# Dealing the gathers of a cross network over more half groups, with a rearranged beginning

## The chip, the cores and the metric

One core of one Trainium2 chip runs the whole program in one launch. The metric is device time in microseconds: a run is one execution, and three runs of the kernel before were timed. One further execution was taken with the hardware profiler. PE is TensorE, DVE VectorE, ACT ScalarE, POOL GpSimd, SP SyncE; PEld is PE's weight load.

## The reference

A batch of 512 rows looks up one 16-wide embedding in each of 39 tables (11 of 1000 rows, 10 of 1250, 6 of 12500, 12 of 125000). Then three cross layers follow, summed over the 16 positions, and a small network of three layers on top:

```python
e = stack([tbl_f[ids[:, f]] for f in range(39)], axis=1)      # b 39 16
x0 = xk = e
for W in [f0, f1, f2]:                                        # each to 128
    z = einsum('bfd,bgd->bfgd', x0, xk).reshape(b, f * g, d)
    xk = einsum('bpd,pm->bmd', z, W); outs.append(xk)
z = concatenate(outs, axis=1).sum(-1)                         # b 384
h = concatenate([z, dense_ctx], axis=1)                       # b 400
h = relu(h @ W_top1 + b_top1); h = relu(h @ W_top2 + b_top2)
y = h @ W_top3
```

Inputs and weights are float32.

## The kernel before

The batch is cut into four chunks of 128 rows (c), a chunk into four groups of 32 rows (G runs over all 16, gi is the group in its chunk). A group has 32 x 16 = 512 columns (row, position), which are four tiles of 128. Its work is written as ten slots (s), and L is the slot in the chunk, 10 gi + s.

**Lookups.** A table's rows are fetched by POOL with an indirect DMA of 128 rows per table and chunk (`gather`, L413) into `e_next`, which has two buffers, for even and odd chunks. In chunk 0 the 21 small tables are not gathered: each lies in SBUF as a matrix, a matmul with a one-hot row (DVE makes it from the spread index) picks a piece of k rows, and DVE masks and sums the piece (`pick`). Tables of one batch share a bank of 512 columns; with k of 8 and 16 there are eight such rounds. ACT copies each result to `e_next` (L548).

**Laps.** The embeddings of a group are stored to DRAM with the features one after the other and repeated (`store_laps`, two DMAs), so that a row shifted by any number of features can be loaded. SP loads for a group the `base` (L319), the `shifted` rows in three parts (`load_part`, L328) and leftovers (`load_left`, twelve DMAs). For chunk c + 1 the laps are stored by SP at group gi = 2 of chunk c, ahead of the loads of two groups later. The scalars of a chunk are copied by ACT to `ep` (`keep_ep`, L542), stored by `store_ep` and loaded by `load_e` and `load_eblk` in other layouts.

**Layer 1** of group G + 1 is formed during group G: DVE multiplies base and shifted rows (L688), ACT rounds the product to fp32r (L489), DVE keeps the rest, PE contracts (three matmuls, high and low parts). In slot 8 ACT casts the sum x1 (`keep_x1_hi`, L507) and copies the base of the group after next to PSUM (`keep_base`, L495), which waits for its load. Group 0 is formed at the beginning on its own in plain float32 (L674, L956).

**Layer 2** is 40 units of three matmuls per group (L851 to L853), four a slot. Half of the units go to DVE, which multiplies each 128 columns by a row's scalar and adds them up (L730); the other half go to ACT, which scales them into `scaled` (L520). POOL adds the latter up (`add`, six steps per half group of five slots, two tiles each) and joins both sums after each group (L453). `scaled` is single: ACT waits for POOL's step of the half group before. The last of these waits, in slots 3 and 8, is for POOL's step 5, the end of that half group.

**Gathers.** The 39 gathers of each later chunk stand in POOL's program between the steps of the adds. `gather_plan` says which half group ("phase") issues which. 22 of chunk 1 (`EARLY`) are issued ahead of the adds.

**Layer 3 and the top** of a chunk run in slots of the chunk after it (PE L864, L872, ACT L530, L535), those of the last chunk at the end.

**The beginning on each engine.** SP issues the loads of the weights, then waits for the embeddings and stores and loads laps. POOL gathers chunk 0 (18 tables), subtracts a part of w1 (L422), gathers early ones of chunk 1. ACT casts w1 and w0, copies lookups, stores laps 1 to 3. DVE works the lookup rounds with the sum of w0 among them (L662), then low halves of w0 and w1 (L761, L767).

Of the kernel before, what the change touches and what calls it, by code (L numbers as in the profile page):

```python
# [6 lines left out]
F32 = mybir.dt.float32  # L7
# [5 lines left out]
P = 128  # L13
# [3 lines left out]
GPC = 4  # L17
# [33 lines left out]
DMA_ENGINES = 16  # L51
SMALL_K = {1000: 8, 1250: 16}
W0_AFTER = 3
W1_CUT = 20 * M
EARLY = 22
# [4 lines left out]
EP_AT = 28  # L60
# [66 lines left out]
def gather_plan():  # L127


    plan = {}  # L130
    for c in range(1, CHUNKS):
        todo = [(c, f) for f in range(F)]
        if c == 1:
            del todo[:EARLY]
            phases = range(0, 5)
        else:
            first = 2 * GPC * (c - 2) + 5
            phases = range(first, first + 2 * GPC)
        n = -(-len(todo) // len(phases))
        for i, x in enumerate(todo):  # L140
            plan.setdefault((phases[i // n], i % n), []).append(x)
    return plan


def build(nc, ids, tables, w0a_d, w0b_d, f1, f2, wt1_d, wtd_d, wt2_d, bt2_d, wt3_d, dense_t, rank_d, small_d, small_ids,
# [10 lines left out]
    with ctx:  # L156
# [3 lines left out]
        def sem(name):  # L160
            return ctx.enter_context(nc.semaphore(name))
# [70 lines left out]
        rank_in, tables_in, cut_ok, cut_f32_ok = (sem(n) for n in ("rank_in", "tables_in", "cut_ok", "cut_f32_ok"))  # L232
# [55 lines left out]

        block = ctx.enter_context(nc.Block())
# [3 lines left out]
        def _(sp):  # L293
# [4 lines left out]
            for k in per_k:  # L298
                sp.dma_start(small_tables[k], small_d[k]).then_inc(tables_in, 16)
# [5 lines left out]

            def lap_rows(G, at, dims):

                lap = et_dram[G // GPC, G % GPC]
                return bass.AP(tensor=lap.tensor, offset=lap.offset + at * COLS,
                               ap=[[n * COLS, size] for n, size in dims[:-1]] + [[1, dims[-1] * COLS]])  # L310
# [10 lines left out]

            def load_part(G, h):

                t0, t1 = PARTS[h]
                sp.wait_ge(et_stored[G % GPC], 32 * (G // GPC + 1))
                if G > 0:
                    sp.wait_ge(pairs_ok, KT * (G - 1) + t1)
                sp.dma_start(shifted[0:MAIN, t0:t1, :].rearrange("p t n -> p (t n)"),  # L328
                             lap_rows(G, t0, [(1, F), (FULL, KPT), t1 - t0])).then_inc(shifted_in[h], 16)
                sp.dma_start(shifted[MAIN:P, t0:t1, :].rearrange("p t n -> p (t n)"),  # L330
                             lap_rows(G, FULL * KPT + t0, [(1, SPARE), t1 - t0])).then_inc(shifted_in[h], 16)
# [31 lines left out]
            for h in range(len(PARTS)):  # L363
                load_part(0, h)
            load_left(0)
            load_part(1, 0)
            load_part(1, 1)
            load_base(1)
            load_part(1, 2)
# [9 lines left out]
            for G in range(GROUPS):  # L379
# [5 lines left out]
                if G + 2 < GROUPS:  # L385
                    load_base(G + 2)
                    for h in range(len(PARTS)):
                        load_part(G + 2, h)
                    load_left(G + 2)
# [11 lines left out]
        def _(pool):  # L401
# [16 lines left out]
            for f in others:  # L418
                gather(0, f)

            pool.wait_ge(w1h_ok, 2)
            nc.gpsimd.tensor_tensor(w1l[:, W1_CUT:], w1_raw[:, W1_CUT:], w1h[:, W1_CUT:].bitcast(F32),  # L422
                                    ALU.subtract).then_inc(w1l_ok, 1)
# [48 lines left out]
        def _(act):  # L472
# [87 lines left out]
            store_laps(act, 0, 2)  # L560
            store_laps(act, 0, 3)
# [39 lines left out]
        def _(dve):  # L601
# [152 lines left out]
            def keep_y(c):  # L754
# [4 lines left out]

            dve.wait_ge(w0h_ok, 1)  # L760
# [58 lines left out]
        def _(pe):  # L819
# [252 lines left out]
```

## Time and profile before

| | us |
|---|---|
| three runs | 680.87, 679.90, 683.12 |
| median | 680.87 |
| the profiled execution | 682.58 |
| its span | 680.8 |
| mean granted clock of TensorE | 0.975 |

Busy in the span: PE 637.9 us, DVE 537.3, ACT 483.8, POOL 555.1. The times of the rows are counted from the start of the span. The busy time of PE is that of pipelined matmuls and holds short waits, so a PE that is nearly always busy can still be paced by another engine.

### The profile page before, as it was taken

How to read it: one execution, taken by the hardware profiler on the slowest of the kernel's cores; microseconds unless marked ns; L12 is line 12 of the kernel's file. 1: busy time of each engine (PE TensorE's matmuls, PEld its weight loads, DVE VectorE, ACT ScalarE, POOL GpSimd, SP SyncE). 2: the span in 40 equal slices, each digit the busy share in tenths (PEclk: the TensorE clock that was granted, in tenths of full speed). 3: DMA queues.
4: the chain of work that ended last, by engine and by line, in shares of the span. 5: the costliest groups of instructions: out<-in, count | busy, mean ns of one | idle time of the engine just before them, and what ended most of it. 6: DMA issues, size and time to landing. Idle time of an engine off the chain costs nothing.

```text
span 680.8 us, 11242 instructions
## 1 busy us (share of the span) xinstructions
PE 637.9 (94%) x2951; PEld 511.8 (75%) x2951; DVE 537.3 (79%) x1526; ACT 483.8 (71%) x1530; POOL 555.1 (82%) x538
## 2 busy tenths in 40 slices
PE   5539999999999999979999999999999999999977
PEld 5316878777778888867777888886777888887757
DVE  3937999998798888885789888888789888887550
ACT  3505888788888767657888767767888776767860
POOL 6878999999999999989789999996578666767550
PEclk9759999999999999997999999999999999999999
DMA  8297832055222321035312322025411221000000
GB/s 265 53 208 188 293 90 81 16 104 150 79 67 71 62 87 38 4 64 158 98 47 72 76 81 61 5 31 156 116 59 62 77 82 57 5 2 0 1 1 0
DMA packets 70930, 53.92 MB, mean 79 GB/s; under 512 B 55201, under 2 KB 57361, under 8 KB 70530
## 3 DMA queue, kind: packets, MB, share of 16 engines
q1 hardware_dynamic: 58482, 51.07, 26.1%
q0 software_dynamic: 4320, 1.11, 1.9%
q10 hardware_dynamic: 8064, 1.02, 1.0%
q8 instruction: 23, 0.38, 0.2%
q14 instruction: 41, 0.34, 0.2%
HBM read 49.90 MB, written 3.28 MB: 78 GB/s over the span
## 4 chain that ended last, share of the span: by engine, by line
POOL 46%; PE 39%; issue 5%; SPq 3%; ACT 3%; DMA 3%; DVE 1%; POOLq 0%; ACTq 0%; DVEq 0%
POOL scaled L439 17%; POOL e_next L413 16%; PE l_ps L851 9%; PE l_ps L853 9%; PE l_ps L852 9%; POOL scaled L441 6%; PE l_ps L864 4%; POOL scaled L443 3%; PE l_ps L872 3%; ACT scaled L520 2%; POOL xp L446 2%; POOL xd L453 2%; SPq L271 1%; PE l_ps L829 1%; PE l_ps L830 1%
## 5 line engine op out<-in xcount | busy, mean ns | idle before, releaser
L520 ACT ACTIVATE scaled<-l_ps,e_bd 128x128 f32<-128x128 f32 x1280 | 348.8, 385 | 98.4 <-PE l_ps L853 95.7
L730 DVE SCALAR_TENSOR_TENSOR xd<-l_ps,e_bd,xd 128x128 f32<-128x128 f32 x1152 | 332.0, 344 | 74.5 <-PE l_ps L853 69.6
L439 POOL TENSOR_TENSOR scaled<-scaled 128x512 f32<-128x512 f32 x192 | 244.0, 1295 | 58.3 <-ACT scaled L520 57.4
L851 PE MATMUL l_ps<-w1h,x1h 128*128 128x512 f32 (+1 forms) x640 | 281.1, 439 | 7.2 <-ACT scaled L520 5.5
L853 PE MATMUL l_ps<-w1h,x1l 128*128 128x512 f32 (+1 forms) x640 | 250.3, 391 | 0.0
L852 PE MATMUL l_ps<-w1l,x1h 128*128 128x512 f32 (+1 forms) x640 | 250.3, 391 | 0.0
L413 POOL DMA_INDIRECT e_next<-in_tbl,idx_all x135 | 134.3, 995 | 28.3 <-issue 16.0
L851 PEld LDWEIGHTS l_ps<-w1h,x1h 128*128 128x128 f32 x640 | 121.3, 190 | 45.4 <-ACT scaled L520 10.1
L853 PEld LDWEIGHTS l_ps<-w1h,x1l 128*128 128x128 f32 x640 | 120.8, 189 | 26.1
L852 PEld LDWEIGHTS l_ps<-w1l,x1h 128*128 128x128 f32 x640 | 121.6, 190 | 20.7
L441 POOL TENSOR_TENSOR scaled<-scaled 128x512 f32<-128x512 f32 x63 | 80.1, 1298 | 13.5 <-ACT scaled L520 13.2
L688 DVE TENSOR_TENSOR pair_ps<-base_ps,shifted 128x512 f32<-128x512 f32 (+1 forms) x105 | 73.3, 698 | 3.1
L489 ACT CAST ph<-pair_ps 128x512 fp32r<-128x512 f32 (+1 forms) x105 | 67.6, 644 | 3.0 <-DVE pair_ps L688 2.5
L696 DVE TENSOR_TENSOR pl<-pair_ps,ph 128x512 fp32r<-128x512 f32 x90 | 61.2, 680 | 0.0
L872 PEld LDWEIGHTS l_ps<-gs,w 128*128 128x128 f32 x312 | 53.6, 193 | 10.0
L530 ACT COPY gs<-l_ps 128x320 f32<-128x320 f32 x62 | 47.2, 763 | 19.4 <-PE l_ps L864 19.2
L872 PE MATMUL l_ps<-gs,w 128*128 128x128 f32 x312 | 54.4, 276 | 0.0
L864 PE MATMUL l_ps<-eblk,xd 128*128 128x320 f32 x124 | 44.2, 439 | 4.1 <-DVE xd L738 3.1
L443 POOL TENSOR_TENSOR scaled<-scaled 128x256 f32<-128x256 f32 x63 | 45.7, 751 | 0.4
L726 DVE TENSOR_SCALAR xd<-l_ps,e_bd 128x128 f32<-128x128 f32 x64 | 22.4, 349 | 19.4 <-PE l_ps L853 19.3
L829 PE MATMUL l_ps<-ph,w0h 128*128 128x512 f32 x90 | 36.5, 405 | 0.0
L831 PE MATMUL l_ps<-ph,w0l 128*128 128x512 f32 x90 | 35.5, 395 | 0.0
(80 smaller groups left out, 410.8 us busy)
## 6 DMA issues: line engine op xcount, KB each, us to landing
shifted<-et_dram SPq DMA_DIRECT2D x48, 468.0 KB
base<-et_dram SPq DMA_DIRECT2D x16, 234.0 KB
base<-et_dram SPq DMA_DIRECT2D x92, 40.0 KB
shifted<-et_dram SPq DMA_DIRECT2D x92, 40.0 KB
gs<-in_f SPq DMA_DIRECT2D x1, 2496.0 KB, 15.2
w<-in_f SPq DMA_DIRECT2D x1, 2496.0 KB, 9.5
e_next<-in_tbl,idx_all POOLq DMA_INDIRECT x135
shifted<-et_dram SPq DMA_DIRECT2D x48, 44.0 KB
```

The source lines that it names most:

```text
L413: nc.gpsimd.indirect_dma_start(out=e_next[:, c % 2, f, :], out_offset=None, in_=tables[f], in_offset=bass.IndirectOffsetOnAxis(ap=idx_all[ ...
L439: nc.gpsimd.tensor_tensor(s[step + 1], s[step], s[step + 1], ALU.add).then_inc(pool_added, 1)
L441: nc.gpsimd.tensor_tensor(s[3], s[3], s[4], ALU.add).then_inc(pool_added, 1)
L489: nc.scalar.copy(ph[0:r, n % 2, :], pair_ps[0:r, :]).then_inc(pair_hi, 1)
L520: last = nc.scalar.activation(scaled[:, 2 * ja + tt, i * M:(i + 1) * M], l2_ps[:, 2 + tt, i * M:(i + 1) * M], ACT.Copy, scale=e[:, FOFF[j] ...
L688: nc.vector.tensor_tensor(pair_ps[0:r, :], base_ps[0:r, :], shifted[0:r, t, :], ALU.mult).then_inc(pairs_ok, 1)
L730: nc.vector.scalar_tensor_tensor(out=acc, in0=y, scalar=e_col, in1=acc, op0=ALU.mult, op1=ALU.add).then_inc(fma_done, 1)
L851: nc.tensor.matmul(y, xh, w1h[:, rows], start=True, stop=False)
L852: nc.tensor.matmul(y, xh, w1l[:, rows], start=False, stop=False)
L853: nc.tensor.matmul(y, xl, w1h[:, rows], start=False, stop=True).then_inc(y_ready, 1)
L864: nc.tensor.matmul(bank[:, 0:SB8 * FG], xd[:, q // TPG, q % TPG, :], eblk[:, q, :], start=True, stop=True).then_inc(g_done, 1)
L872: mm = nc.tensor.matmul(l3_ps[:, 0:P], w2[:, f, :], gs[:, f, :], start=(f == 0), stop=(f == F - 1))
```

## The change

- `gather_plan`: the 15 gathers of chunk 1 that are not early and the 78 of chunks 2 and 3 are one list, dealt evenly over half groups 0 to 19. 24 gathers of chunk 1 are early in place of 22.
- `EP_AT`: the scalars of the next chunk are copied in slot 31 of a chunk in place of 28.
- Lookups: the tables of 1250 rows have k = 10 in place of 16, so three tables go in a round and there are seven rounds. The row of the one-hot is the index's low 7 bits and the piece the rest. PE waits for each of the two table loads on its own.
- w1's second part is subtracted by DVE in place of POOL; the sum of w0 moves on DVE behind the gathers of chunk 0, and both parts of w1 behind it. On ACT the casts of w1 move behind the copies of the lookups and that of w0 behind the first loads.
- Group 0's shifted rows: parts 0 and 2 are loaded from ACT's queue, part 1 from SP's. ACT stores laps 1 to 3 after them, after the scalars' store and load.

```diff
 DENSE = 16
-DMA_ENGINES = 16
-SMALL_K = {1000: 8, 1250: 16}
-W0_AFTER = 3
+SMALL_K = {1000: 8, 1250: 10}
+LO_SHIFT = 7
-EARLY = 22
+EARLY = 24
+GATHER_PHASES = 2 * GPC * (CHUNKS - 2) + 4
-EP_AT = 28
+EP_AT = 31
 def gather_plan():
-    plan = {}
-    for c in range(1, CHUNKS):
-        todo = [(c, f) for f in range(F)]
-        if c == 1:
-            del todo[:EARLY]
-            phases = range(0, 5)
-        else:
-            first = 2 * GPC * (c - 2) + 5
-            phases = range(first, first + 2 * GPC)
-        n = -(-len(todo) // len(phases))
-        for i, x in enumerate(todo):
-            plan.setdefault((phases[i // n], i % n), []).append(x)
+    plan, per_phase = {}, collections.Counter()
+    todo = [(1, f) for f in range(EARLY, F)] + [(c, f) for c in range(2, CHUNKS) for f in range(F)]
+    for n, x in enumerate(todo):
+        phase = n * GATHER_PHASES // len(todo)
+        plan.setdefault((phase, per_phase[phase]), []).append(x)
+        per_phase[phase] += 1
     return plan
...
             sp.wait_ge(eblk_zero, 1)
             load_base(0)
-            for h in range(len(PARTS)):
-                load_part(0, h)
+            load_part(sp, 0, 1)
             load_left(0)
...
             for f in others:
                 gather(0, f)
-            pool.wait_ge(w1h_ok, 2)
-            nc.gpsimd.tensor_tensor(w1l[:, W1_CUT:], w1_raw[:, W1_CUT:], w1h[:, W1_CUT:].bitcast(F32),
-                                    ALU.subtract).then_inc(w1l_ok, 1)
             for f in range(EARLY):
                 gather(1, f)
...
             nc.scalar.copy(eblk[:].rearrange("p q n -> p (q n)"), zeros).then_inc(eblk_zero, 1)
-            act.wait_ge(w1_in, 16)
-            nc.scalar.copy(w1h[:, 0:W1_CUT], w1_raw[:, 0:W1_CUT]).then_inc(w1h_ok, 1)
-            act.wait_ge(w0_sum, 1)
-            nc.scalar.copy(w0h[:], w0_s).then_inc(w0h_ok, 1)
-            nc.scalar.copy(w1h[:, W1_CUT:], w1_raw[:, W1_CUT:]).then_inc(w1h_ok, 1)
...
+            act.wait_ge(w1_in, 16)
+            nc.scalar.copy(w1h[:, 0:W1_CUT], w1_raw[:, 0:W1_CUT]).then_inc(w1h_ok, 1)
+            nc.scalar.copy(w1h[:, W1_CUT:], w1_raw[:, W1_CUT:]).then_inc(w1h_ok, 1)
             act.wait_ge(looked_kept, len(small))
             act.wait_ge(filled, 2)
             keep_ep(0)
-            store_laps(act, 0, 1)
+            load_part(act, 0, 0)
+            load_part(act, 0, 2)
             store_ep(act, 0)
+            act.wait_ge(w0_sum, 1)
+            nc.scalar.copy(w0h[:], w0_s).then_inc(w0h_ok, 1)
...
             load_e(act, 0)
-            store_laps(act, 0, 2)
-            store_laps(act, 0, 3)
+            for gi in range(1, GPC):
+                store_laps(act, 0, gi)
             keep_x1_hi(0)
             keep_base(1)
...
-                if b == W0_AFTER:
-                    dve.wait_ge(w0_in, 32)
-                    nc.vector.tensor_tensor(w0_s, w0_a, w0_b, ALU.add).then_inc(w0_sum, 1)
...
+            dve.wait_ge(gathered[0], gathers(0))
+            dve.wait_ge(w0_in, 32)
+            nc.vector.tensor_tensor(w0_s, w0_a, w0_b, ALU.add).then_inc(w0_sum, 1)
+            for n, cut_at in enumerate((slice(0, W1_CUT), slice(W1_CUT, F * M))):
+                dve.wait_ge(w1h_ok, n + 1)
+                nc.vector.tensor_tensor(w1l[:, cut_at], w1_raw[:, cut_at], w1h[:, cut_at].bitcast(F32),
+                                        ALU.subtract).then_inc(w1l_ok, 1)
             dve.wait_ge(w0h_ok, 1)
...
-            dve.wait_ge(w1h_ok, 1)
-            nc.vector.tensor_tensor(w1l[:, 0:W1_CUT], w1_raw[:, 0:W1_CUT], w1h[:, 0:W1_CUT].bitcast(F32),
-                                    ALU.subtract).then_inc(w1l_ok, 1)
             for t in range(KT):
                 form_first_pairs(t)
...
-            pe.wait_ge(tables_in, 16 * len(per_k))
             for b, (k, first_f, fs) in enumerate(batches):
+                if first_f == 0:
+                    pe.wait_ge(table_in[k], 16)
                 pe.wait_ge(one_hot, b + 1)
```

## Rows read from the trace of the kernel before

**Rows 1.** The page: busy us and share of each engine; granted clock in 40 slices.
```profile
PE 637.9 (94%) x2951; PEld 511.8 (75%) x2951; DVE 537.3 (79%) x1526; ACT 483.8 (71%) x1530; POOL 555.1 (82%) x538
...
PEclk9759999999999999997999999999999999999999
```

**Rows 2.** Chain of waits: shares by engine, then pieces (start us, us, what).
```profile
POOL 46%; PE 39%; issue 5%; SPq 3%; ACT 3%; DMA 3%; DVE 1%; POOLq 0%; ACTq 0%; DVEq 0%
...
294.09 2.33 DMA e_next<-in_tbl,idx_all
...
302.86 2.61 DMA base<-et_dram
```

**Rows 3.** Timeline of ACT, slot 8 copies: start us, us, instruction, [idle before <-releaser].
```profile
148.50 0.59 ACT L507 CAST x1h<-l_ps 128x512 fp32r<-128x512 f32 x1
...
222.61 0.59 ACT L507 CAST x1h<-l_ps 128x512 fp32r<-128x512 f32 x1 [0.38 <-PE l_ps L834]
...
299.23 0.59 ACT L507 CAST x1h<-l_ps 128x512 fp32r<-128x512 f32 x1 [1.04 <-PE l_ps L834]
305.50 0.59 ACT L495 COPY base_ps<-base 128x512 f32<-128x512 f32 x1 [5.68 <-DMA base<-et_dram]
...
347.07 0.59 ACT L507 CAST x1h<-l_ps 128x512 fp32r<-128x512 f32 x1
...
458.40 0.59 ACT L507 CAST x1h<-l_ps 128x512 fp32r<-128x512 f32 x1 [1.04 <-PE l_ps L834]
461.48 0.59 ACT L495 COPY base_ps<-base 128x512 f32<-128x512 f32 x1 [2.49 <-DMA base<-et_dram]
...
501.05 0.59 ACT L507 CAST x1h<-l_ps 128x512 fp32r<-128x512 f32 x1
```

**Rows 4.** Timeline of POOL, first adds of half groups 0, 1, 6, 7 and 8.
```profile
63.48 2.55 POOL L439 TENSOR_TENSOR scaled<-scaled 128x512 f32<-128x512 f32 x2
...
80.48 2.55 POOL L439 TENSOR_TENSOR scaled<-scaled 128x512 f32<-128x512 f32 x2
...
167.23 2.53 POOL L439 TENSOR_TENSOR scaled<-scaled 128x512 f32<-128x512 f32 x2
...
185.36 2.52 POOL L439 TENSOR_TENSOR scaled<-scaled 128x512 f32<-128x512 f32 x2
...
204.94 2.55 POOL L439 TENSOR_TENSOR scaled<-scaled 128x512 f32<-128x512 f32 x2
```

**Rows 5.** Timeline of all engines at the beginning: gathers beside VectorE's subtractions and sum.
```profile
20.93 0.95 POOL L413 DMA_INDIRECT e_next<-in_tbl,idx_all  x1 [0.30 <-issue]
...
22.19 2.15 POOL L413 DMA_INDIRECT e_next<-in_tbl,idx_all  x1 [0.30 <-issue]
22.42 1.09 DVE L662 TENSOR_TENSOR scaled<-scaled 128x896 f32<-128x896 f32 x1
...
26.86 5.34 POOL L422 TENSOR_TENSOR w1l<-gs,w1h 128x2432 fp32r<-128x2432 f32 x1
...
33.38 2.83 DVE L767 TENSOR_TENSOR w1l<-gs,w1h 128x2560 fp32r<-128x2560 f32 x1
...
34.16 2.85 POOL L413 DMA_INDIRECT e_next<-in_tbl,idx_all  x1 [0.30 <-issue]
```

**Rows 6.** The same timeline from the end of the lookups to layer 2.
```profile
31.89 1.26 ACT L542 COPY ep<-e_next 128x624 f32<-128x624 f32 x1
...
41.09 3.58 ACTq L270 DMA_DIRECT2D et_dram<-e_next  x1
...
44.42 1.29 DVE L674 TENSOR_TENSOR xd<-base,shifted 128x512 f32<-128x512 f32 x2 [8.22 <-DMA shifted<-et_dram]
44.70 4.05 ACTq L271 DMA_DIRECT2D et_dram<-e_next  x1
...
55.84 0.47 PE L851 MATMUL l_ps<-w1h,x1h 128*128 128x512 f32 x1 [1.50 <-DVE x1l L702]
...
61.12 2.18 ACT L520 ACTIVATE scaled<-l_ps,e_bd 128x128 f32<-128x128 f32 x8
```

More of the change, by code:

```diff
@@ L1 @@
+import collections
 from contextlib import ExitStack
@@ L231, in build @@
         small_ids_in = sem("small_ids_in")
-        rank_in, tables_in, cut_ok, cut_f32_ok = (sem(n) for n in ("rank_in", "tables_in", "cut_ok", "cut_f32_ok"))
+        rank_in, cut_ok, cut_f32_ok = (sem(n) for n in ("rank_in", "cut_ok", "cut_f32_ok"))
+        table_in = {k: sem(f"table_in{k}") for k in per_k}
         mask_ok = sem("mask_ok")
@@ L287, in load_e, with lap_rows, load_part @@
             queue.dma_start(e_bd[:, c % 2], e_dram[c % 2].rearrange("(q p) f -> p q f", p=P)).then_inc(e_in, 16)
+        def lap_rows(G, at, dims):
+            lap = et_dram[G // GPC, G % GPC]
+            return bass.AP(tensor=lap.tensor, offset=lap.offset + at * COLS,
+                           ap=[[n * COLS, size] for n, size in dims[:-1]] + [[1, dims[-1] * COLS]])
+        def load_part(queue, G, h):
+            t0, t1 = PARTS[h]
+            queue.wait_ge(et_stored[G % GPC], 32 * (G // GPC + 1))
+            if G > 0:
+                queue.wait_ge(pairs_ok, KT * (G - 1) + t1)
+            queue.dma_start(shifted[0:MAIN, t0:t1, :].rearrange("p t n -> p (t n)"),
+                         lap_rows(G, t0, [(1, F), (FULL, KPT), t1 - t0])).then_inc(shifted_in[h], 16)
+            queue.dma_start(shifted[MAIN:P, t0:t1, :].rearrange("p t n -> p (t n)"),
+                         lap_rows(G, FULL * KPT + t0, [(1, SPARE), t1 - t0])).then_inc(shifted_in[h], 16)
         block = ctx.enter_context(nc.Block())
@@ L298, in _ @@
             for k in per_k:
-                sp.dma_start(small_tables[k], small_d[k]).then_inc(tables_in, 16)
+                sp.dma_start(small_tables[k], small_d[k]).then_inc(table_in[k], 16)
             sp.dma_start(w0_a, w0a_d).then_inc(w0_in, 16)
@@ L304, in _ @@
             sp.dma_start(dense_sb[0:DENSE, :], dense_t).then_inc(dense_in, 16)
[L306 to L310, printed above, removed]
             def load_base(G):
@@ L320, in load_base @@
                 sp.dma_start(base[MAIN:P, :], lap_rows(G, 0, [(1, SPARE), 1])).then_inc(base_in, 16)
[L322 to L331, printed above, removed]
             def load_left(G):
@@ L362, in _ @@
             load_base(0)
-            for h in range(len(PARTS)):
-                load_part(0, h)
+            load_part(sp, 0, 1)
             load_left(0)
-            load_part(1, 0)
-            load_part(1, 1)
+            load_part(sp, 1, 0)
+            load_part(sp, 1, 1)
             load_base(1)
-            load_part(1, 2)
+            load_part(sp, 1, 2)
             load_left(1)
@@ L387, in _ @@
                     for h in range(len(PARTS)):
-                        load_part(G + 2, h)
+                        load_part(sp, G + 2, h)
                     load_left(G + 2)
@@ L606, in _ @@
             for k in per_k:
-                nc.vector.tensor_scalar(cut[k][0].bitcast(I32), idx_small[k], k.bit_length() - 1, None,
+                nc.vector.tensor_scalar(cut[k][0].bitcast(I32), idx_small[k], P - 1, None,
+                                        ALU.bitwise_and).then_inc(cut_ok, 1)
+                nc.vector.tensor_scalar(cut[k][1].bitcast(I32), idx_small[k], LO_SHIFT, None,
                                         ALU.arith_shift_right).then_inc(cut_ok, 1)
-                nc.vector.tensor_scalar(cut[k][1].bitcast(I32), idx_small[k], k - 1, None,
-                                        ALU.bitwise_and).then_inc(cut_ok, 1)
             for n, k in enumerate(per_k):
@@ L1054 @@
     for k, fs in per_k.items():
-        parts = -(-arrays[f"tbl_{fs[0]}"].shape[0] // (k * DMA_ENGINES)) * DMA_ENGINES
-        small = np.zeros((parts * k, len(fs), D), arrays[f"tbl_{fs[0]}"].dtype)
+        small = np.zeros((k * P, len(fs), D), arrays[f"tbl_{fs[0]}"].dtype)
         for i, f in enumerate(fs):
@@ L1060 @@
         arrays[f"small{k}"] = np.ascontiguousarray(
-            small.reshape(parts, k, len(fs), D).transpose(0, 2, 1, 3)).reshape(parts, len(fs) * k * D)
+            small.reshape(k, P, len(fs), D).transpose(1, 2, 0, 3)).reshape(P, len(fs) * k * D)
     nc = _bacc.Bacc("TRN2", target_bir_lowering=False, num_devices=1)
```

## The prediction, made before the change was run

> **What bounds the kernel now.** I read the page's busy times first, then the chain of waits, then the ScalarE and GpSimd timelines group by group. The page [rows 1] shows PE at 94%, so a shorter wait on another engine pays only where PE stands still. The chain [rows 2] gives GpSimd 46% all the same, because of pieces such as these: a gather of the next chunk (2.33 us to landing) ends late, the chunk's laps are stored only then, and the base of the next chunk's first group (2.61 us) comes behind them.
>
> Where that hurts is in ScalarE's copies of slot 8 of each group [rows 3]. The cast of x1 (L507) is a clock for the groups, and the copy of the base (L495) follows it. In group 6 the copy waits 5.68 us for the base of chunk 2, in group 10 2.49 us for that of chunk 3. From slot 8 of group 6 to slot 8 of group 7 it takes 347.07 - 299.23 = 47.84 us; from group 10 to group 11 501.05 - 458.40 = 42.65 us. These two pairs do the same work. Without its wait the second is 42.65 - 2.49 = 40.2 us. So the first loses 47.84 - 40.2 = 7.6 us, its wait and about 2 us more, and the second 2.5 us.
>
> GpSimd is the other clock [rows 4]. A first half group with four gathers takes 80.48 - 63.48 = 17.0 us, one with five 185.36 - 167.23 = 18.13 us; a second half, which ends with the join, 204.94 - 185.36 = 19.58 us with five and 1.45 us more than a first half in general, so 18.45 with four. ScalarE may not scale into slot 8's buffers before GpSimd has ended the first half of the same group, so GpSimd stops PE where it falls behind the ScalarE clock.
>
> **Part 1, the gathers over 20 half groups.** Before, 17 gathers of chunk 1 lie in half groups 0 to 4 (4, 4, 4, 4, 1) and the 39 of each later chunk in eight half groups (seven of 5, one of 4), ending in half groups 12 and 20. After, 93 are dealt 5, 5, 4, 5, 5, 4 and so on; chunk 1 ends at the first step of half group 3, chunk 2 at the second of 11, chunk 3 at the fourth of 19. Each chunk is complete a half group or more before group 2, 6 or 10, in which its laps are stored. For chunk 2 that is some 18 us before today's time, against a wait of 5.68 us: the wait goes, what is late next is nothing (base, first part and leftover loads come behind it with over 10 us to spare). I take all of it: 7.6 + 2.5 = 10.1 us.
>
> The price lies in chunk 0. Groups 0 to 2 had 8, 8 and 6 gathers; they get 10, 9 and 9. From GpSimd's first add, called T0, the end of group 2's first half comes after (18.13 + 19.58) + (17.0 + 19.58) + 18.13 = 92.4 us. The 148.50 of ScalarE's clock there is before's; the scaling comes 1.0 us behind it (two copies of 0.6 that overlap a little), and PE may have work for part of the next slot, a tenth of a group of 40.2. So PE's slack is between 1.0 and 5.0 us; I take 1.7, near the lower end, as its four banks hold one slot alone. PE is later than before by T0 + 92.4 - 148.5 - 1.7 = T0 - 57.8 us. Before, T0 was 63.48, with lighter groups behind it.
>
> **Part 2, GpSimd's beginning: what T0 becomes.** The subtraction L422 (5.34 us, [rows 5]) leaves GpSimd; two early gathers come in (24 for 22). Gathers follow each other every 22.19 - 20.93 = 1.26 us, 1.25 over many. But a gather that meets a VectorE tensor_tensor with both inputs in SBUF is held until that has ended, and then takes 0.8 us: the one at 22.19 ends at 24.34, L662 at 23.51; the one at 34.16 ends at 37.01, L767 at 36.21 [rows 5]. The change puts L662 behind the gathers of chunk 0, so the 18th starts at 24.7 and lands at 24.7 + 2.3 = 27.0; the early ones start at 25.9 and would end at 25.9 + 24 x 1.25 - 0.3 = 55.6. VectorE then runs, from 27.0 on, the sum of w0 (1.09), both low halves of w1 (2.83 and, for 2432 columns in place of 2560, 2.7) and w0l (1.6), and then seven pairs of 0.65, all against the early gathers. Held gathers lose, by the rule of the two rows, about 1.05, 1.6, 1.4 and 1.0 us in the four long ones and 0.3 each in five of the seven pairs: 6.6 us. T0 = 55.6 + 6.6 = 62.2 us, 1.3 us earlier than now. Bounds: 55.6 with no such hold, 66 if each long one cost its whole length (8.2) and each pair 0.3.
>
> So PE is late by 62.2 - 57.8 = 4.4 us in group 2. Later groups do not add to it: GpSimd needs 36.6 to 37.7 us a group and 148 a chunk, ScalarE's clock with layer 3 in it more. At group 4 GpSimd's first half ends at T0 + 165.5 = 227.7, against 222.61 + 4.4 + 1.7 = 228.7 [rows 3].
>
> The Trainium skill, page "SBUF — State Buffer", section "Who interferes with whom", states that a VectorE instruction with two SBUF inputs contends with GpSimd's reads, but also that in its probe tensor_tensor did not stall a DMA, as it infers since writing descriptors takes the other interface. By that second statement T0 would be set by ScalarE, the first rival below; this trace disagrees, with gathers of 2.15 and 2.85 us against 0.95.
>
> **Part 3, the first chunk up to layer 2.** Today the lookups end at 31.89, the first pair is formed at 44.42 and layer 2 starts at 55.84 [rows 6]. Seven rounds in place of eight, the first table waited for alone, and w0's sum and the w1 copies out of the way: I estimate 25 to 26 us for the end of the lookups, and at worst today's 31.9. The last gather, at 27.0, then ends last. Laps stored 4.9 us earlier, and the first part issued beside the base in place of behind it (1 to 2 us): first pair near 38.5, layer 2 near 50. That needs VectorE done with w1 and w0 by then: 27.0 + 1.09 + 2.83 + 2.7 = 33.6, then w0l behind ScalarE's cast of w0, near 37.5; about even. Moved past: on ScalarE, its two loads, the scalars' store, the casts of w1 and w0 now stand ahead of all three remaining lap stores, with the cast of x1 behind these. On SP the loads of group 1 wait for lap 1, which is now stored some 10 us later than lap 0; SP has nothing else to do. What does it bring? The first add needs two slots of scaling, 61.12 + 1.09 - 55.84 = 6.4 us behind the start of layer 2, so GpSimd could begin at 56.4, but its early gathers run to 62.2. The 6 us of the start are waited off at GpSimd: worth 0 in the sum, and lost cover costs nothing until layer 2 starts after 55.8.
>
> **Part 4, scalars in slot 31.** The copy (1.26 us where it stands alone, [rows 6]) leaves slot 8 of each third group, where two other copies stand, for slot 1 of the next, ahead of the slots that also copy layer 3's results. SP waits for it in store_ep and behind it holds the next base, needed some 25 us later. Between 1.26 us gained and 1.26 lost per chunk; in chunk 0 it is inside GpSimd's wait. I take 0.3 gained in each of two chunks, 0.6, the nearest to nothing that the crowded slot 8 allows.
>
> **Sum.** 10.1 + 0.6 - 4.4 = 6.3 us off a span of 680.8. The profiled execution took 682.58 with 1.78 around its span, 1.7 over the median of 680.87; so 680.87 - 6.3 = 674.6, told as 674.5.
>
> **Rivals.**
> (a) Gathers aren't held by VectorE; T0 falls to 56.4, set by ScalarE. For it: the early gathers have then only their own 30 us to run. Against: the two held rows. GpSimd's half of group 2 ends at 148.8, PE is 1.4 us ahead of today: 680.87 - 1.4 - 10.7 = 668.8.
> (b) PE, stopped for 2 us in most half groups of chunk 0, loses clock. For it: the page's PEclk digit is 7 in the slice of the wait of group 6, and about 2 us of its 7.6 are beyond the wait. Against: group 10's wait of 2.49 us shows no loss in its slice [rows 1]. Two to four such losses: 4 us in the mean, 678.5; a T0 of 66 gives the same.
> (c) Slower: ScalarE's queue at the start. Lap stores are issued there in 3.58 and 4.05 us, 7.6 for the last lap, while loads fill the engines [rows 6]; uncrowded they are well under 2. Three laps from 40 at 7.6 end at 63, the cast of x1 behind them; layer 2 near 64.5, T0 = 71, PE late by 13 us: 683.3. Over the 0.5% line from T0 = 72 on, with 8 us a lap. Against: SP's loads of group 1 now wait for lap 1 and so don't crowd the first one.
> (d) The split does less than it says: a wait of the kind of group 6 stays since SP is held elsewhere; about 679. SP's loads of group 7 are out some 30 us before the wait, so there's little for it.
>
> **Chances.** Forecast 0.61 (own range 671.5 to 677.4), (a) 0.13, (b) 0.14, (c) 0.09, (d) 0.03. What three runs can tell from no change is about 0.5%, 3.4 us. Faster: forecast 0.58 and (a) 0.13, 0.71; same: 0.03 of the forecast, (b), (d), 0.20; slower: (c), 0.09. The range for 8 in 10 reaches from 668 to 681.
>
> **What would show it.** Right: no wait at L495 in groups 6 and 10, L507 there 40 us apart from the next; T0 at 61 to 64 with gathers of over 1.5 us between 27 and 38; layer 2 near 50 with ScalarE waiting for GpSimd in groups 1 to 3; L507 of group 2 near 153. Wrong: T0 under 58, or L507 of group 2 before 149 (then rival a), lap stores of several us with the cast of x1 behind them (c), PEclk under 9 between 60 and 170 (b), a wait at L495 that stays (d).

## The result: 679.3 us, a third of the gain that was forecast

| | us |
|---|---|
| after, median of 20 runs (lowest, highest) | 679.26 (677.02, 682.38) |
| before, median of 20 runs on the same chips | 681.33 |
| ratio, 95% interval | 0.9972 [0.9960, 0.9985] |
| profiled execution of after, its span | 681.53, 679.7 |
| mean granted clock of TensorE in it | 0.967 |

The change makes the kernel 2.1 us faster, where 6.3 were forecast. The 679.3 us lie outside the forecast's own range (671.5 to 677.4), inside the one for 8 in 10 (668 to 681), and under the 0.5% that the prediction drew as its line between faster and same. The waits that it should remove are gone. But it put a new stop of TensorE into chunk 0, and the granted clock fell there as it had fallen at the old one. The page of the kernel after, to be read beside [rows 1] and [rows 2]: busy us and share, the granted clock in 40 slices, and the shares of the chain that ended last.

```profile
PE 639.1 (94%) x2951; PEld 514.4 (76%) x2951; DVE 535.7 (79%) x1524; ACT 482.6 (71%) x1530; POOL 548.7 (81%) x537
...
PEclk9677999997999999999999999999999999999979
...
PE 75%; POOL 19%; issue 3%; ACT 1%; DVE 1%; DMA 0%; POOLq 0%; ACTq 0%
```

The clock's 7 in the slice from 306 to 323 us has gone, and another stands in the slice from 153 to 170 us. In the chain, DMA has fallen to 0% and SP's queue is no longer named.

The timeline of ScalarE in the kernel after, which answers [rows 3] (start us, us, instruction, idle before and its releaser; L494 is the cast of x1, L482 the copy of the base, L507 the scaling):

```profile
148.58 0.59 ACT L494 CAST x1h<-l_ps 128x512 fp32r<-128x512 f32 x1 [0.16 <-PE l_ps L828]
153.14 2.17 ACT L507 ACTIVATE scaled<-l_ps,e_bd 128x128 f32<-128x128 f32 x8 [3.48 <-POOL xp L438]
...
193.40 0.59 ACT L494 CAST x1h<-l_ps 128x512 fp32r<-128x512 f32 x1
...
304.68 0.59 ACT L494 CAST x1h<-l_ps 128x512 fp32r<-128x512 f32 x1 [1.05 <-PE l_ps L828]
305.16 0.60 ACT L482 COPY base_ps<-base 128x512 f32<-128x512 f32 x1
...
345.43 0.59 ACT L494 CAST x1h<-l_ps 128x512 fp32r<-128x512 f32 x1
...
456.73 0.59 ACT L494 CAST x1h<-l_ps 128x512 fp32r<-128x512 f32 x1 [1.05 <-PE l_ps L828]
457.22 0.59 ACT L482 COPY base_ps<-base 128x512 f32<-128x512 f32 x1
...
497.47 0.59 ACT L494 CAST x1h<-l_ps 128x512 fp32r<-128x512 f32 x1
```

In groups 6 and 10 the copy of the base follows the cast with no wait. From group 6 to 7 it now takes 345.43 - 304.68 = 40.75 us, from 10 to 11 497.47 - 456.73 = 40.74. In group 2 ScalarE waits 3.48 us for GpSimd's end of the half group, and group 3's cast comes at 193.40, where it came at 187.93 before, in ScalarE's timeline of the kernel before:

```profile
187.93 0.59 ACT L507 CAST x1h<-l_ps 128x512 fp32r<-128x512 f32 x1
```

What TensorE did there: its own timeline (the last matmul ahead of the stop and the first behind it), and then the windows (stretch, its length, busy us of PE, PEld, DVE, ACT and POOL with the number of instructions, granted clock, DMA share, GB/s), all of the kernel after.

```profile
150.95 0.40 PE L847 MATMUL l_ps<-w1h,x1l 128*128 128x512 f32 x1
154.33 0.79 PE L845 MATMUL l_ps<-w1h,x1h 128*128 128x512 f32 x1 [2.98 <-ACT scaled L507]
```

```profile
152.00:154.00 2.00, 0.00 (x0) 0.00 (x0) 1.71 (x5) 0.86 (x4) 1.98 (x4) 0.85 0.29 66
154.00:156.00 2.00, 1.67 (x4) 1.37 (x5) 0.00 (x0) 1.31 (x6) 1.89 (x2) 0.50 0.13 41
156.00:158.00 2.00, 2.00 (x6) 1.52 (x6) 0.00 (x0) 1.85 (x7) 1.93 (x2) 0.50 0.06 4
158.00:160.00 2.00, 2.00 (x6) 1.56 (x5) 0.85 (x3) 0.43 (x2) 1.84 (x3) 0.50 0.00 0
160.00:162.00 2.00, 2.00 (x10) 1.61 (x9) 1.97 (x7) 1.20 (x5) 1.98 (x3) 0.94 0.06 4
```

TensorE stands for 2.98 us. The clock then stays at its lower level, 1.2 GHz, until about 160.2 us, and 2 us hold 6 matmuls in place of 10. The kernel before shows the same thing at its old wait, in TensorE's timeline and in the windows behind it:

```profile
307.21 0.79 PE L851 MATMUL l_ps<-w1h,x1h 128*128 128x512 f32 x1 [4.33 <-ACT scaled L520]
```

```profile
306.00:308.00 2.00, 0.79 (x2) 0.69 (x3) 0.00 (x0) 2.00 (x9) 0.76 (x1) 0.65 0.75 264
308.00:310.00 2.00, 2.00 (x7) 1.50 (x6) 0.00 (x0) 2.00 (x6) 1.86 (x3) 0.50 0.66 219
310.00:312.00 2.00, 2.00 (x6) 1.59 (x5) 0.51 (x2) 1.45 (x6) 1.98 (x2) 0.50 0.71 216
312.00:314.00 2.00, 2.00 (x7) 1.54 (x6) 1.46 (x6) 0.18 (x1) 1.84 (x3) 0.65 0.45 126
```

So what the prediction read as a wait "and about 2 us more" is a stop of 4.33 us and 2.76 us of slower matmuls: 47.84 - 40.75 = 7.09 us in all. The change exchanges this for a stop of 2.98 us with 2.4 us of slower matmuls: from the cast of group 2 to that of group 3 it takes 193.40 - 148.58 = 44.82 us, before 187.93 - 148.50 = 39.43, and 44.82 - 39.43 - 2.98 = 2.41.

The beginning of the kernel after, in the timelines of GpSimd (gathers L408, first add of half group 0 L431, end of group 2's first half L438, the add behind it) and of VectorE (sum of w0 L752, first low part of w1 L755), to be read beside [rows 4, 5]:

```profile
25.88 0.94 POOL L408 DMA_INDIRECT e_next<-in_tbl,idx_all  x1 [0.30 <-issue]
27.13 1.73 POOL L408 DMA_INDIRECT e_next<-in_tbl,idx_all  x1 [0.31 <-issue]
29.16 2.43 POOL L408 DMA_INDIRECT e_next<-in_tbl,idx_all  x1 [0.30 <-issue]
31.89 2.30 POOL L408 DMA_INDIRECT e_next<-in_tbl,idx_all  x1 [0.30 <-issue]
...
60.79 2.56 POOL L431 TENSOR_TENSOR scaled<-scaled 128x512 f32<-128x512 f32 x2
...
152.58 0.86 POOL L438 TENSOR_TENSOR xp<-scaled 128x128 f32<-128x128 f32 x2
153.40 2.49 POOL L431 TENSOR_TENSOR scaled<-scaled 128x512 f32<-128x512 f32 x2
```

```profile
26.95 1.09 DVE L752 TENSOR_TENSOR scaled<-scaled 128x896 f32<-128x896 f32 x1 [4.02 <-DMA e_next<-in_tbl,idx_all]
27.95 2.82 DVE L755 TENSOR_TENSOR w1l<-gs,w1h 128x2560 fp32r<-128x2560 f32 x1
```

The gather at 29.16 ends at 31.59, 0.8 us behind the subtraction that ends at 27.95 + 2.82 = 30.77: held, as in [rows 5].

The same stretch on ScalarE and TensorE, which answers [rows 6]: the first lap store, the cast of x1, the base of group 1, and the start of layer 2.

```profile
41.89 1.33 ACTq L266 DMA_DIRECT2D et_dram<-e_next  x1
...
47.09 0.59 ACT L494 CAST x1h<-l_ps 128x512 fp32r<-128x512 f32 x1 [11.05 <-issue]
56.16 0.59 ACT L482 COPY base_ps<-base 128x512 f32<-128x512 f32 x1 [8.49 <-DMA base<-et_dram]
```

```profile
48.54 0.77 PE L845 MATMUL l_ps<-w1h,x1h 128*128 128x512 f32 x1 [2.54 <-DVE x1l L692]
```

Lap stores take 1.33 us and less, and layer 2 starts at 48.54 in place of 55.84. ScalarE can't scale until 56.7, though: its copy of group 1's base waits 8.49 us, since lap 1 is now stored after `load_e` and the base loaded behind group 1's first two parts (light_base below changes both).

### The profile page after: what moved, and what is told of

It reads as the page before. It is cut to its first block, busy times and chain, and to the rows that moved or that the text cites. A ratio compares the mean times of both kernels' runs of the same rounds, so it can differ in the third digit from the quotient of the medians.

```text
span 679.7 us, 11237 instructions
## 1 busy us (share of the span) xinstructions
PE 639.1 (94%) x2951; PEld 514.4 (76%) x2951; DVE 535.7 (79%) x1524; ACT 482.6 (71%) x1530; POOL 548.7 (81%) x537
## 4 chain that ended last, share of the span: by engine, by line
PE 75%; POOL 19%; issue 3%; ACT 1%; DVE 1%; DMA 0%; POOLq 0%; ACTq 0%
PE l_ps L845 18%; PE l_ps L847 17%; PE l_ps L846 17%; POOL e_next L408 10%; POOL scaled L431 6%; PE l_ps L866 5%; PE l_ps L858 5%; PE l_ps L823 3%; PE l_ps L824 2%; PE l_ps L825 2%; POOL scaled L433 2%; PE l_ps L899 1%; POOL scaled L435 1%; ACT scaled L507 1%; PE l_ps L883 1%
## 5 line engine op out<-in xcount | busy, mean ns | idle before, releaser
L507 ACT ACTIVATE scaled<-l_ps,e_bd 128x128 f32<-128x128 f32 x1280 | 347.9, 384 | 108.8 <-PE l_ps L847 101.5
L431 POOL TENSOR_TENSOR scaled<-scaled 128x512 f32<-128x512 f32 x192 | 243.7, 1292 | 59.0 <-ACT scaled L507 58.0
L408 POOL DMA_INDIRECT e_next<-in_tbl,idx_all x135 | 134.0, 993 | 29.3 <-issue 16.8
L866 PEld LDWEIGHTS l_ps<-gs,w 128*128 128x128 f32 x312 | 55.0, 199 | 10.0
L866 PE MATMUL l_ps<-gs,w 128*128 128x128 f32 x312 | 55.8, 283 | 0.0
```

Source lines behind the costliest of these rows:

```text
L408: nc.gpsimd.indirect_dma_start(out=e_next[:, c % 2, f, :], out_offset=None, in_=tables[f], in_offset=bass.IndirectOffsetOnAxis(ap=idx_all[ ...
L431: nc.gpsimd.tensor_tensor(s[step + 1], s[step], s[step + 1], ALU.add).then_inc(pool_added, 1)
L507: last = nc.scalar.activation(scaled[:, 2 * ja + tt, i * M:(i + 1) * M], l2_ps[:, 2 + tt, i * M:(i + 1) * M], ACT.Copy, scale=e[:, FOFF[j] ...
L866: mm = nc.tensor.matmul(l3_ps[:, 0:P], w2[:, f, :], gs[:, f, :], start=(f == 0), stop=(f == F - 1))
```

## Where the time went: two profiles of each kernel

Before and after were each profiled a second time. The texts put on record ahead of these two runs:

> The kernel before as it is, for a second profile. The profile of the changed kernel needs 70.95 us from the x1 cast of group 14 to the end, that of the kernel before 68.43. If this is chance (when the clock falls and comes back in the last 30 us), a second profile of the kernel before differs from the first by as much; if it belongs to the change, it is at 68 to 69 again.

> The changed kernel once more, for a second profile of it. Theory A (the stop of TensorE and the fall of the granted clock at 153 to 160 us belong to the new dealing): the x1 cast of group 3 starts at 192 to 194 us, the clock in 154:160 is 0.5, and the stretches 6 to 7 and 10 to 11 are 40.7 each again. Theory B (the fall was a chance of that one execution): ScalarE's wait for GpSimd's sum in group 2 stays (2.3 to 3.5 us), but the clock stays at 1.00 and group 3 starts near 190. For the end: if the stretch from the cast of group 14 to the end of the span is again 70.5 to 71, the kernel after has a longer tail; if 68 to 69.5, the tail varies from execution to execution.

The second execution of before took 680.96 us (span 679.1), that of after 678.62 (span 676.8). The casts of x1 split each span into pieces (us):

| piece | forecast | first: before, after | difference | second: before, after | difference |
|---|---|---|---|---|---|
| start to cast of group 3 | +4.4 | 187.93, 193.40 | +5.5 | 188.20, 191.65 | +3.5 |
| group 6 to 7 | -7.6 | 47.84, 40.75 | -7.1 | 45.97, 40.75 | -5.2 |
| group 10 to 11 | -2.5 | 42.65, 40.74 | -1.9 | 42.86, 40.72 | -2.1 |
| cast of group 14 to the end | 0 | 68.43, 70.95 | +2.5 | 68.12, 69.69 | +1.6 |
| the other pieces, slot 31 | -0.6 | | -0.1 | | 0.0 |
| sum | -6.3 | 680.8, 679.7 | -1.1 | 679.1, 676.8 | -2.3 |

The second profile of before, TensorE's timeline and then the windows behind the stop of group 6:

```profile
306.66 0.50 PE L851 MATMUL l_ps<-w1h,x1h 128*128 128x512 f32 x1 [3.42 <-ACT scaled L520]
```

```profile
308.00:310.00 2.00, 2.00 (x6) 1.56 (x5) 0.00 (x0) 2.00 (x7) 1.86 (x2) 0.53 0.83 193
310.00:312.00 2.00, 2.00 (x7) 1.54 (x6) 1.11 (x4) 0.88 (x4) 1.98 (x3) 0.62 0.66 171
```

The second profile of after, the same two views behind the stop of group 2:

```profile
153.76 0.79 PE L845 MATMUL l_ps<-w1h,x1h 128*128 128x512 f32 x1 [2.98 <-ACT scaled L507]
```

```profile
152.00:154.00 2.00, 0.24 (x1) 0.25 (x2) 1.15 (x3) 1.44 (x6) 1.99 (x3) 0.85 0.24 59
154.00:156.00 2.00, 2.00 (x5) 1.56 (x6) 0.00 (x0) 1.30 (x6) 1.84 (x3) 0.50 0.12 27
156.00:158.00 2.00, 2.00 (x8) 1.59 (x7) 0.43 (x2) 1.73 (x7) 1.98 (x3) 0.80 0.05 4
```

Both stops came again with the fall, so theory A of the second text holds in its mechanism. It missed in size: the cast of group 3 came at 191.65, just under its 192, and the clock was at 0.50 only until 156.8 us, where the text had 160. What differs is how long the clock stayed low. Worked out from such rows (2 us at 0.50 count as 2 us low, 2 us at 0.80 as 0.8), it was 6.8 us in the first profile of each and 3.4 in the second. In the twelve profiles of this study, nine stops of TensorE of 1.76 to 4.33 us lie between the cast of group 0 and that of group 14, and all nine were followed by the lower level; the slower matmuls cost 2.2 to 2.8 us where it lasted 6.8, 1.2 to 1.8 where it lasted 3.4. The stops of 0.60 to 1.40 us there, seven of them, were followed by no fall. One example is that of group 10 in the kernel before ([rows 3]), 1.14 us in TensorE's own timeline, though ScalarE waited 2.49:

```profile
463.19 0.50 PE L851 MATMUL l_ps<-w1h,x1h 128*128 128x512 f32 x1 [1.14 <-ACT scaled L520]
```

The length of a stop isn't all, though. From the start of layer 2 to the cast of group 0 the twelve profiles have 18 stops of 1.49 to 4.59 us, and four of them (1.49 in light_base, 1.50 in before, 2.31 in ep28, 2.73 in beginning_only) were followed by no fall; what sets these apart stays open. The moment of the fall goes with the length of the low stretch: in the nine stops it stayed low for 6.8 us where it fell 0.6 to 1.4 us ahead of the stop's end (five), and for 3.4 where it fell 0.4 us ahead of it or up to 1.6 behind it (four).

The Trainium skill, page "TensorE: Matmul & The Clock Gate", section "Terms", puts the penalty of throttled time at that time times the share of the clock that is lost, a half here. That gives estimates of 3.4 and 1.7 us for the two lengths. Where the whole low time lies behind the stop (before_again, half_light, light_base) this case's rows agree, with 1.7 to 1.8 us for 3.4; where a part of it falls into the stop itself (from 153.4 to 154.33 in the first profile of after), they lie below, at 2.2 to 2.8 and at 1.2.

The end varies from execution to execution, whatever the kernel. In all twelve profiles TensorE stops for 3.13 or 3.14 us some 47 us behind group 14's cast, for VectorE's last sum. TensorE's timeline, before and then after:

```profile
659.58 1.34 PE L864 MATMUL l_ps<-eblk,xd 128*128 128x320 f32 x4 [3.14 <-DVE xd L738]
```

```profile
655.92 2.50 PE L858 MATMUL l_ps<-eblk,xd 128*128 128x320 f32 x4 [3.13 <-DVE xd L728]
```

The clock falls in that stop or up to 2 us behind it, and the order is the same as above: the earlier the fall, the longer the low stretch. Where it is low for 3.4 us the end takes 68.1 to 68.4 us (both profiles of before, and light_base and lighter_base_split below, which have the end of the kernel after), for 6.8 us 69.4 to 69.7 (five profiles, plan_only with the end of before among them), for 10.2 us 70.8 to 71.0 (three). The two recorded texts alone would not have settled this: by the first, before's 68.12 speaks for the change, and after's 69.69 lies between the two cases of the second. What sets the moment of the fall in an execution stays open, and so does whether after draws a long stretch more often than before.

## Experiments

Each ratio is to runs of the kernel before on the same chip; their medians there are 681.26 to 681.52 us. plan_only and beginning_only were run 12 times, the others 4 or 5.

**The two halves apart.** plan_only is before with the new `gather_plan` alone (22 early gathers); beginning_only is after with the old one and `EARLY = 22`.

```diff
-    plan = {}
-    for c in range(1, CHUNKS):
...
+    plan, per_phase = {}, collections.Counter()
+    todo = [(1, f) for f in range(EARLY, F)] + [(c, f) for c in range(2, CHUNKS) for f in range(F)]
+    for n, x in enumerate(todo):
+        phase = n * GATHER_PHASES // len(todo)
...
```

> The kernel before with the new dealing alone (95 gathers over half groups 0 to 19; 22 early; the old beginning; scalars in slot 28). Theory: the dealing takes the two waits for the base away (9 us: 7.1 at group 6 to 7 and 1.9 at 10 to 11, as the changed kernel's x1 casts show) and makes GpSimd too full in chunk 0. T0 stays 63.5, group 2's first half ends at 63.5 + 92.4 = 155.9, PE waits there 5 us or more, with the half clock after it some 8; time 679 to 681. Rival, that the 5.5 us lost in chunk 0 come from the new beginning (ScalarE's queue, late base of group 1): then chunk 0 is as before and the time is 672 to 673.

> The changed kernel with the old dealing (17 gathers of chunk 1 as 4, 4, 4, 4, 1 behind 22 early ones, later chunks in eight half groups). Theory: no wait of PE for GpSimd in groups 1 to 3, x1 cast of group 2 at 147 to 148, PE clock full between 130 and 170; but the base copies of groups 6 and 10 wait again, 2.5 to 5 us and up to 2.5 us. The beginning gives at most the 2 to 3 us by which GpSimd starts earlier: 677 to 679. Rival, that the beginning is worth nothing since GpSimd sets the pace anyway: 680.5 to 681.5.

plan_only took 680.32 us, ratio 0.9996 [0.9984, 1.0008]; beginning_only 679.47, ratio 0.9980 [0.9964, 0.9997], just above the 677 to 679 of its text. ScalarE's timeline, first of plan_only in group 2, then of beginning_only in group 6:

```profile
154.20 1.14 ACT L516 ACTIVATE scaled<-l_ps,e_bd 128x128 f32<-128x128 f32 x4 [3.50 <-POOL xp L442]
```

```profile
302.01 0.59 ACT L488 COPY base_ps<-base 128x512 f32<-128x512 f32 x1 [4.69 <-DMA base<-et_dram]
```

The dealing alone exchanges one stop for another, and they weigh the same: from group 6 to 7 40.75 us as in after, but TensorE stopped for 3.00 us in group 2 with the clock low behind it, group 3 at 194.27. (The text had a stop of 5 us or more: GpSimd's first add came at 62.19 us, not 63.5, and group 2's cast 1.1 us later than before.) The new beginning keeps the old stop (46.47 us from group 6 to 7) and gains ahead of it, with no wait of ScalarE for GpSimd in chunk 0: group 0 at 81.76 and group 3 at 185.43, 2.3 and 2.5 us earlier than before.

**The price in chunk 0.** light_0 is after with four gathers in each of half groups 0 to 5 and five in the rest (four in the last); half_light lies between. `gather_plan` takes its counts from the list.

```diff
-GATHER_PHASES = 2 * GPC * (CHUNKS - 2) + 4
+PER_PHASE = 6 * [4] + 14 * [5]                                           # light_0
+PER_PHASE = [5, 4, 5, 4, 4, 4, 5, 5, 5, 5, 4, 4] + 7 * [5] + [4]         # half_light
...
```

> The changed kernel with the 93 gathers dealt 4 to each of the six half groups of groups 0 to 2 and 5 to each of the next fourteen. Theory that GpSimd's load in chunk 0 is what ate the gain: group 2's first half ends at about 60.8 + 87.9 = 148.7, so PE doesn't wait in slots 3 and 8, the clock stays full, the x1 cast of group 3 comes at 187 to 188.5 in place of 193.4 and the waits for the base stay away: 672.5 to 675. Rival, that the loss moves on to groups 4 to 6, which now have ten gathers each: x1 cast of group 6 no earlier than 303, 677 to 679.

> The changed kernel with 22 gathers in the half groups 0 to 4 (5, 4, 5, 4, 4; then 4, 5, 5, 5, 5, 4, 4, seven of 5 and one of 4), where the change has 24 and the light dealing 20. GpSimd ends group 2's first half near 151.2, some 1.4 us past what PE can ride over. Theory A, that PE's stop costs twice, once as a wait and once as half clock when the stop is long enough to make the clock fall: no fall of the clock between 150 and 165, x1 cast of group 3 at 188.5 to 189.5, time 674 to 675. Theory B, that the loss goes with the number of gathers alone: half way between 187.8 and 193.4, x1 cast of group 3 at 190.6, time 676.

light_0 took 673.02 us, ratio 0.9882 [0.9866, 0.9898]; half_light 674.53 (674.2 to 678.64), ratio 0.9907 [0.9887, 0.9927]. ScalarE's wait in group 2 and the window behind it in light_0, and then the wait in half_light:

```profile
149.74 3.61 ACT L508 ACTIVATE scaled<-l_ps,e_bd 128x128 f32<-128x128 f32 x13 [0.64 <-POOL xp L439]
```

```profile
150.00:160.00 10.00, 9.79 (x41) 6.91 (x40) 9.28 (x29) 8.80 (x34) 9.55 (x9) 1.00 0.11 28
```

```profile
151.10 1.14 ACT L508 ACTIVATE scaled<-l_ps,e_bd 128x128 f32<-128x128 f32 x4 [2.29 <-POOL xp L439]
```

Four gathers moved out of the first five half groups (20 for 24) take ScalarE's wait from 3.48 to 0.64 us. TensorE doesn't stop, the clock stays at 1.00, group 3 is at 187.82, and the kernel is 6.2 us faster than after by the medians. The text's rival, that the loss moves on, fell: ScalarE waits 1.73 and 1.87 us for GpSimd in groups 5 and 6, but TensorE doesn't stop there, and group 6's cast comes at 299.08. So what after lost in chunk 0 against before came from GpSimd's share of gathers, and the waits of groups 6 and 10 stay away without it (40.68 us from 6 to 7). It doesn't bring back what the new beginning could give: beginning_only has group 3 at 185.43. In half_light's profile the wait of 2.29 us became a stop of 1.79 us with the clock low for 3.4 us, and group 3 at 190.61. That execution was its slowest, 678.64 us; the median of its five lies near light_0's. So its median agrees with the time of the text's theory A and its profile with the cast of theory B, though not with A's clock that doesn't fall; whether TensorE stopped in the other executions wasn't profiled.

**Scalars in slot 28 again.**

```diff
-EP_AT = 31
+EP_AT = 28
```

> The changed kernel with the scalars copied in slot 28 again. If the copy in slot 31 costs 0.55 us per chunk (40.75 from slot 8 of group 6 to that of group 7, where 40.2 was reckoned): 678 to 678.5, and that stretch 40.2 or less. If slot 28 is the crowded one, as was forecast: 679.5 to 680.5 and the stretch 41 or more.

ep28 took 679.08 us, ratio 0.9966 [0.9953, 0.9979], and the stretches are 40.70 and 40.72 us: no difference to after (40.75 and 40.74). Neither a gain nor a loss by the slot shows in the stretches, and the interval of the time is too wide for the 0.6 us forecast; both theories of the text fall.

**What the beginning leaves.** light_base is light_0 with lap 1 stored by ACT ahead of `load_e`, and group 1's base loaded by SP ahead of its parts. light_base_split also cuts VectorE's subtraction of w1 into ten pieces of at most 512 columns. lighter_base_split takes more gathers out of chunk 0.

```diff
-            load_part(sp, 1, 0)
-            load_part(sp, 1, 1)
             load_base(1)
-            load_part(sp, 1, 2)
+            for h in range(len(PARTS)):
+                load_part(sp, 1, h)
...
+            store_laps(act, 0, 1)
             load_e(act, 0)
-            for gi in range(1, GPC):
+            for gi in range(2, GPC):
...
-                nc.vector.tensor_tensor(w1l[:, cut_at], w1_raw[:, cut_at], w1h[:, cut_at].bitcast(F32),
-                                        ALU.subtract).then_inc(w1l_ok, 1)
+                for at in range(cut_at.start, cut_at.stop, 4 * M):
+                    part = slice(at, min(at + 4 * M, cut_at.stop))
+                    nc.vector.tensor_tensor(w1l[:, part], w1_raw[:, part], w1h[:, part].bitcast(F32),
+                                            ALU.subtract).then_inc(w1l_ok, 1)
...
+PER_PHASE = [4, 4, 4, 3, 3, 3, 5, 5, 5, 6, 6, 6] + 7 * [5] + [4]         # lighter_base_split
```

> The light dealing (4 to each of the six half groups of chunk 0, 5 to the next fourteen), and the base of group 1 sooner: ScalarE stores lap 1 ahead of the load of the scalars, SP loads the base of group 1 ahead of its three parts. Theory: the copy of that base at 56.4, for which ScalarE waited 9.1 us, comes at 48 to 51 and ScalarE starts to scale so much earlier; but GpSimd's early gathers end at 60.7 all the same, and group 2's half ends at 149 to 150 as before: x1 cast of group 2 at 146 to 148, time 671 to 673. Rival, that ScalarE's late start set the pace of chunk 0: then the whole 6 us come, 666 to 668.

> The same with the two low halves of w1 subtracted in ten pieces of up to 512 columns. If a gather is held until the VectorE instruction with two SBUF inputs in progress ends, no gather takes over 1.6 us, where the changed kernel has 1.73, 2.43, 2.30 and 1.71, and the early gathers end 1.5 to 2.5 us sooner; the time falls by about as much, 669.5 to 671.5. If such an instruction doesn't hold gathers, as one reading of the Trainium skill (SBUF, State Buffer) has it, the gathers and the time stay as in the kernel without the pieces.

> light_base_split with a still lighter beginning: gathers per half group 4,4,4,3,3,3,5,5,5,6,6,6 then seven of 5 and one of 4. Theory A (with the subtraction in pieces and base loaded early, what is left of chunk 0's price is ScalarE's wait of about 1.4 us in group 2, and GpSimd has room in groups 4 and 5): the wait goes, group 3 starts 1 to 1.5 us earlier than in light_base_split, and the time is 667.5 to 669. Theory B (six gathers in a half group of groups 4 and 5 make GpSimd late there): a wait for GpSimd's sum shows in group 4 or 5, the x1 cast of group 6 is no earlier than before the edit, and the time is 669.5 to 672.

| | median us | ratio to before | first add | cast of group 0 | cast of group 3 |
|---|---|---|---|---|---|
| light_0 | 673.02 | 0.9882 [0.9866, 0.9898] | 60.73 | 83.57 | 187.82 |
| light_base | 671.72 | 0.9852 [0.9831, 0.9873] | 60.36 | 77.09 | 187.10 |
| light_base_split | 669.31 | 0.9824 [0.9804, 0.9844] | 57.12 | 77.39 | 182.45 |
| lighter_base_split | 668.15 | 0.9810 [0.9797, 0.9823] | 56.47 | 77.42 | 181.08 |

ScalarE's copy of group 1's base in light_base; then GpSimd and VectorE at 27 to 34 us in light_base_split:

```profile
48.17 0.59 ACT L482 COPY base_ps<-base 128x512 f32<-128x512 f32 x1 [1.31 <-DMA base<-et_dram]
```

```profile
27.21 1.73 POOL L408 DMA_INDIRECT e_next<-in_tbl,idx_all  x1 [0.30 <-issue]
29.25 0.94 POOL L408 DMA_INDIRECT e_next<-in_tbl,idx_all  x1 [0.30 <-issue]
30.49 0.94 POOL L408 DMA_INDIRECT e_next<-in_tbl,idx_all  x1 [0.30 <-issue]
```

```profile
28.04 6.14 DVE L758 TENSOR_TENSOR w1l<-gs,w1h 128x512 fp32r<-128x512 f32 x10
```

The base comes 8.3 us earlier in light_base than in light_0 (48.17 for 56.43), but GpSimd is busy with the early gathers until 60.36 as before, and only 0.7 us is left of the 8.3 at group 3. Group 2's cast comes at 144.21, earlier than the 146 to 148 of the text, and TensorE then stops again for GpSimd, 1.76 us with the clock low for 3.4. In light_base_split the gathers beside the ten short subtractions take 0.94 us each, where those beside the two long ones took 2.43 and 2.30. The one of 1.73 us meets the sum of w0, which is not cut; the text had none over 1.6. Length is not the whole rule either: in the same run two gathers beside VectorE's products of 512 columns, as short as the pieces, took 1.18 and 1.39 us, and why the pieces hold nothing isn't shown. The first add comes 3.2 us earlier (1.5 to 2.5 in the text), TensorE's longest stop between the casts of groups 0 and 3 is 0.96 us, the clock stays at 1.00 there, and group 3 is 4.7 us earlier. In lighter_base_split ScalarE no longer waits for GpSimd's half groups in chunk 0, nor up to group 6; group 3 is 1.4 us earlier and the median 1.2 us lower, as its theory A has it, but the two intervals overlap and don't separate these two kernels by time. Both beat before and after.

## Why the prediction missed, step by step

The waits went as forecast. What failed is the price of a stop of TensorE, on both sides of the sum: too high where the stops go, and without the slower matmuls behind it where one comes. The end, whose code the change leaves as it is, took a further 2.5 and 1.6 us: without it the two pairs of profiles in the table give 3.6 and 3.9 us of the 6.3.

- **The waits go: right.** No copy of the base waits in groups 6 and 10.
- **What they were worth: too large, the step that failed.** Part 1 took 47.84 - 40.2 = 7.6 us and 2.5 from one execution. The unstalled stretch is 40.75 us and not 40.2: subtracting ScalarE's wait of 2.49 us was wrong, since TensorE stopped for only 1.14 of it; the stretch got 1.91 us shorter, and what the remaining 0.8 are isn't shown. And the "about 2 us more" of group 6 were slower matmuls at the lower clock, whose size changes from execution to execution (2.76 us behind the stop of 4.33 in one profile, 1.80 behind 3.42 in the other). Forecast 10.1, measured 9.0 and 7.4.
- **The price in chunk 0: its stop right, its clock left out, the same step again.** GpSimd's half group ends 153.40 - 60.79 = 92.6 us behind the first add (92.4 forecast), and with T0 at 60.79 the formula T0 - 57.8 gives 3.0 us, where TensorE stopped for 2.98. The forecast of 4.4 came from T0 at 62.2; T0 was 1.4 us earlier, and the low clock put 2.4 or 1.2 us on top. So +5.5 and +3.5 us surround the 4.4 for another reason than the one given. The sum counted the surcharge of a stop as a gain in group 6 and didn't count it as a cost in group 2: rival (b) described it, one loss of this kind occurred where it had two to four, its sign (PEclk under 9 between 60 and 170) came true, and light_0 shows the loss's place. The forecast had ScalarE waiting for GpSimd in groups 1 to 3; in after only group 2 shows it.
- **T0: right for the long instructions.** Held gathers cost 5.2 us over their 0.94 (six of them, from 27.13 to 40.66), 6.6 forecast, and light_base_split shows that the long subtractions hold them. The rule that each such instruction holds a gather until it ends doesn't carry over to the short pieces. The Trainium skill, page "SBUF — State Buffer", section "Who interferes with whom", states that in its probe tensor_tensor did not stall a DMA; by that, cutting the subtraction would have left the gathers as they were. The runs disagree: 2.43 and 2.30 us beside the long subtractions, 0.94 beside the short ones.
- **Layer 2 earlier, worth nothing by itself: right in kind.** 48.54 us against "near 50". light_base shows the gate: 8.3 us earlier on ScalarE became 0.7 at group 3. The late base of group 1 was not foreseen; it has the same cover.
- **Slot 31: 0.6 forecast, 0 measured** (ep28).
- **Rivals.** (a) fell, as gathers are held; its sign, the cast of group 2 before 149, was badly chosen, for that cast stands ahead of ScalarE's wait and came at 148.58 though T0 was 60.8. The forecast's own sign, 153, had the same fault: the lateness shows at group 3. (c) fell with lap stores of 0.55 to 1.33 us, (d) with the waits gone. That the measured 679.3 is near the numbers of (b), 678.5, and (d), about 679, is in part luck: no wait of (d)'s kind stayed, and (b)'s single loss accounts for 2.4 or 1.2 us.
- **The end: 0 forecast, +2.5 and +1.6 measured,** from how long the clock stayed low behind a stop that both kernels have. No profile ties that length to the change.

## What to carry to other kernels

Price a stop of the same engine alike on both sides of the sum: if the wait that goes is longer in the trace than its idle time, find out what the rest is, and put the same surcharge on the stop that comes. Read the idle time from the timeline of the engine that bounds, not from the engine that waits on its behalf. And when work is spread evenly, look first at which stretch had room: light_0 moved four gathers out of the first five half groups, and that took 6.2 us off, three times what the whole change had.

## What the runs showed of the hardware beyond expectation

TensorE's stops of 1.76 to 4.33 us in the middle of the kernel were all followed by the lower clock level, nine of nine, and the seven of 0.60 to 1.40 us by none; at the start of layer 2 two stops of 2.31 and 2.73 us were followed by no fall either, so a stop's length alone doesn't settle it. The low stretch behind such a stop lasted 3.4, 6.8 or 10.2 us, longer where the clock fell earlier against the stop's end, so the same code with the same stop of 3.13 us took 68.1 to 71.0 us for its end from execution to execution. Cutting one VectorE subtraction of 2.82 us into pieces of 0.6 let GpSimd's gathers through at 0.94 us each, where they had taken up to 2.43, with the VectorE work as a whole only a little longer (6.14 us for 5.42).
